# Joining two HBM sums in SBUF instead of by accumulating DMAs

**Trace summary.** How to read it: one execution, slowest core, us unless ns; L and a number is a source line. 1 busy time by engine, 2 the same in 40 slices (tenths; PEclk the granted TensorE clock), 3 DMA queues, 4 the chain that set the end, 5 groups by cost and what they waited for, 6 DMA issues and landing times.

```text
span 2048.5 us, 34944 instructions
## 1 busy us (share of the span) xinstructions
PE 1900.7 (93%) x9240; PEld 979.8 (48%) x9241; DVE 1049.2 (51%) x1971; ACT 989.1 (48%) x1927; POOL 952.0 (46%) x1168
## 2 busy tenths in 40 slices
PE   5499999999999999999999879999999999999995
PEld 4344454444445444544433345555555555555552
DVE  2277778787887787778778315121212222222210
ACT  2157666676666666766667623323232323232331
POOL 3444446666665666656533456133333333333351
PEclk9699999999999999999999989999999999999998
DMA  5322234333433443333334489577777777777779
GB/s 183 89 49 71 73 88 143 102 90 124 116 113 94 136 139 106 91 114 103 106 97 145 162 293 343 147 142 142 142 143 142 140 144 141 143 141 143 142 157 187
DMA packets 154757, 275.05 MB, mean 134 GB/s; under 512 B 28624, under 2 KB 60880, under 8 KB 151568
## 3 DMA queue, kind: packets, MB, share of 16 engines
q0 software_dynamic: 43776, 121.51, 28.0%
q1 hardware_dynamic: 107984, 146.87, 25.1%
q10 hardware_dynamic: 2880, 5.24, 0.7%
HBM read 143.03 MB, written 138.36 MB: 137 GB/s over the span
## 4 chain that ended last, share of the span: by engine, by line
PE 73%; DVE 12%; ACT 4%; DMA 3%; issue 3%; POOL 3%; SPq 1%; DVEq 0%; POOLq 0%; ACTq 0%
PE ps_gu L1633 21%; PE ps_pv L1031 9%; PE ps_exp L1018 7%; PE ps_max L1004 7%; DVE mx L847 7%; PE ps_y L1652 7%; PE ps_misc L926 4%; PE ps_y L1656 4%; PE ps_x L1612 4%; PE ps_misc L914 2%; ACT prob L658 2%; DMA out<-yt 2%; PE ps_misc L940 2%; PE ps_misc L975 1%; PE ps_misc L897 1%
## 5 line engine op out<-in xcount | busy, mean ns | idle before, releaser
L847 DVE TENSOR_REDUCE mx<-ps_max 128x2 f32<-128x1024 f32 x512 | 616.1, 1219 | 167.3 <-PE ps_max L1004 155.1
L658 ACT ACTIVATE prob<-ps_exp 128x512 f32<-128x512 f32 x1024 | 584.5, 598 | 184.0 <-PE ps_exp L1018 164.8
L1018 PE MATMUL ps_exp<-qs,ks 98*128 98x512 bf16 x1024 | 395.6, 387 | 20.9 <-ACT prob L658 16.8
L1633 PE MATMUL ps_gu<-wts_sb,xT 128*128 x1152 | 402.7, 493 | 0.0
L1004 PE MATMUL ps_max<-ks,qs 96*128 96x512 bf16 x1024 | 312.6, 387 | 24.5 <-DVE mx L847 24.4
L1382 POOL DMA_INDIRECT out<-yt,idx x72 | 111.9, 1554 | 457.5 <-ACT yt L1445 444.2
L1530 DVE COPY hT<-ps_h 128x384 f32<-128x384 f32 x88 | 49.1, 558 | 482.4 <-PE ps_h L1642 482.4
L1633 PEld LDWEIGHTS ps_gu<-wts_sb,xT 128*128 128x128 f32 x1152 | 207.3, 190 | 169.1 <-issue 54.7
L1031 PE MATMUL ps_pv<-prob,vs 128*32 128x512 f32 x2048 | 250.9, 608 | 0.0
L1432 ACT ACTIVATE gs<-ps_gu 128x192 f32<-128x192 f32 x176 | 58.0, 330 | 367.6 <-PE ps_gu L1633 367.5
L1018 PEld LDWEIGHTS ps_exp<-qs,ks 98*128 98x128 bf16 x1024 | 100.2, 98 | 201.3 <-ACT prob L658 85.9
(11 more groups left out here) (158 smaller groups left out, 2194.4 us busy)
## 6 DMA issues: line engine op xcount, KB each, us to landing
xt<-rows_by_expert SPq DMA_DIRECT2D x144, 264.5 KB, 2.8
dnr_sb<-in_dnr SPq DMA_DIRECT2D x144, 128.0 KB, 2.5
wts_sb<-in_wts POOLq DMA_DIRECT2D x16, 1024.0 KB, 7.2
qk_parts<-parts POOLq DMA_DIRECT2D x128, 120.0 KB, 3.5
qs<-qk_parts SPq DMA_DIRECT2D x64, 192.0 KB, 3.0
x_sb<-in_x SPq DMA_DIRECT2D x16, 512.0 KB, 4.6
qs<-qk_parts SPq DMA_DIRECT2D x64, 128.0 KB, 3.0
x_plus_memory<-am SPq DMA_DIRECT2D x16, 512.0 KB, 5.3
```

What stands on the lines that cost most here:

```text
L658: act.activation(prob[:, s, q], ps_exp[:, q % 2], ACT.Exp, scale=SCALE).then_inc(s_exp, 1)
L847: dve.tensor_reduce(mx[:, k % 2, 4 * s + 2 * p:4 * s + 2 * p + 2], ps_max[:, p], AX_X, ALU.max).then_inc(s_maxd, 1)
L1018: pe.matmul(ps_exp[:, q % 2], ks[0:ROWS + MROWS, kk, s * P:(s + 1) * P], qs[0:ROWS + MROWS, kk, q], start=True, stop=True).then_inc(s_sc, 1)
L1633: mm = pe.matmul(ps_gu[:, i, 0:2 * I], xT[:, i, d], w, start=(d == 0), stop=(d == DC - 1))
```

**Timings so far.**

| | us |
|---|---|
| median of 3 runs | 2050.66 |
| lowest, highest | 2049.6, 2060.19 |
| the profiled execution's own time | 2050.66 |
| its span in the trace | 2048.5 |
| PE busy | 1900.7 (93%) |
| DVE busy | 1049.2 (51%) |
| ACT busy | 989.1 (48%) |
| POOL busy | 952.0 (46%) |

**Reference program.**

```python
def _L0_ffn_ref(hidden_states, router_w, e_bias, gate_up_proj, down_proj, shared_gate_w, shared_up_w, shared_down_w):
    x = hidden_states.reshape(-1, orig_shape[-1])
    scores = jax.nn.sigmoid(x @ router_w.T)
    _, topk_idx = jax.lax.top_k(scores + e_bias[None, :], TOP_K)      # TOP_K = 4
    ...
    routed, _ = jax.lax.scan(step, jnp.zeros_like(x), (gate_up_proj, down_proj, combine.T))
    shared = jax.nn.silu(x @ shared_gate_w.T) * (x @ shared_up_w.T) @ shared_down_w.T
    return (routed + shared).reshape(orig_shape)
x = L0_attn_x
x = x + _L0_attn_ref(_layernorm(x, axis=-1), ...)
x = x + _L0_ffn_ref(_layernorm(x, axis=-1), ...)
```

**Modification.**

`SUM[0]` becomes a scratch array, and `out` is written once. After the last routed add, GpSimd loads both sums of each 256 rows into SBUF (`load_sums`), in the room of the expert weights, with the loads of two such blocks in flight. For the early rows GpSimd adds the two and stores the result to `out`. For the late rows VectorE adds PSUM and the first sum into `yt`, then the second sum (`late_sum`, in place of ScalarE's copy), and SyncE stores `yt` to `out`. The blocks come in the order of first tiles 20, 0, 2, 22, 4, 6, 24, 8, 26, 10, 12, 28, 14, 16, 30, 18.

```diff
--- before.py
+++ after.py
@@ -1085,7 +1085,7 @@
 
 
 
-def feed_forward(nc, ctx, T, io, keep, scratch, heads):
+def feed_forward(nc, ctx, T, io, keep, scratch, out, heads):
 
 
 
@@ -1101,7 +1101,10 @@
     W = DC * 2 * I + D
     POOL_PADS = 4
     PIECES = [[(0, slice(0, I))], [(2 * P, slice(0, P)), (I, slice(P, I))]]
-    ORDER = list(range(EARLY, NT, 2)) + list(range(0, EARLY, 2))
+    ORDER = []
+    for n in range(EARLY // 2):
+        late = EARLY + 2 * (n * LATE // EARLY)
+        ORDER += [t for t in (late, 2 * n) if t not in ORDER]
     ZERO_ROW = sizes(T)[1]
     own = ExitStack()
     done = heads["done"]
@@ -1136,6 +1139,7 @@
     dnr_sb = lent("dnr_sb", [P, 2, D])
 
     wts_flat = wts_sb[:, :, :].rearrange("p e n -> p (e n)")
+    sums = wts_flat.rearrange("p (o t d) -> p o t d", o=2, d=D)
 
     room = wts_flat[:, (E - 2) * W:(E - 2) * W + NR * (E + 9)]
     big = room[:, 0:NR * E].rearrange("p (j e) -> p j e", e=E)
@@ -1170,8 +1174,11 @@
     s_idx = sem("f_tokens")
     s_yst = [sem(f"f_y_stored{r}") for r in range(4)]
     s_add = [sem(f"f_y_added{i}") for i in range(2)]
-    s_join = [sem(f"f_second_sum_added{n}") for n in range(NT // 2)]
-    s_lst = [sem(f"f_late_y_added{r}") for r in range(4)]
+    s_sl = [sem(f"f_sums_loaded{n}") for n in range(NT // 2)]
+    s_sum = sem("f_early_sums_joined")
+    s_half = sem("f_late_half_sums")
+    s_out = sem("f_early_out_stored")
+    s_lst = [sem(f"f_late_out_stored{r}") for r in range(4)]
     s_spg = sem("f_sp_gate")
     s_plg = sem("f_pool_gate")
     s_acg = sem("f_act_gate")
@@ -1257,6 +1264,11 @@
                 sp.dma_start(dnr_sb[i * IR:(i + 1) * IR, pair.par], dnr_w[bass.ds(e, 1)].rearrange("o p d -> (o p) d")).then_inc(
                     s_dn[pair.par], 16)
 
+        def store_out(pair):
+            for i in range(2):
+                wait(s_y, 2 * pair.h + i + 1)
+                sp.dma_start(out[pair.t[i]], yt[:, pair.slot(i)]).then_inc(s_lst[pair.slot(i)], 16)
+
         def pad(e):
 
             row = sp.value_load(padi[0:1, e:e + 1], min_val=0, max_val=ZERO_ROW)
@@ -1296,6 +1308,8 @@
 
                 after(wait, s_yp, following.h - 1)
                 load_rest(following)
+            if before.exists and before.late:
+                store_out(before)
 
         first = [Pair(h, 0, h) for h in range(2)]
         chain = heads["sync"](sp)
@@ -1303,6 +1317,10 @@
         load_x(first[0])
         load_x(first[1])
         pairs(sp, body)
+        store_out(Pair(H2 - 1, (H2 - 1) // 2, (H2 - 1) % 2))
+        for r in range(4):
+            sp.wait_ge(s_lst[r], 16 * (LATE // 4))
+        sp.wait_ge(s_out, 16 * (EARLY // 2))
 
     def gpsimd(pool):
         def wait(s, n):
@@ -1392,29 +1410,31 @@
         for i in range(2):
             wait(s_add[i], 16 * (NR // 2))
 
+        def load_sums(n):
+            t = ORDER[n]
+            for o in range(2):
+                src = SUM[o][t * P:(t + 2) * P].rearrange("(t p) d -> p t d", p=P)
+                pool.dma_start(sums[:, o, t:t + 2], src).then_inc(s_sl[n], 16)
+
         def join(n):
-
-            rows = slice(ORDER[n] * P, (ORDER[n] + 2) * P)
-            pool.dma_start(SUM[0][rows], SUM[1][rows], accum_op=ALU.add,
-                           max_dma_last_dim=8192).then_inc(s_join[n], 16)
-
-        def add_late(pair):
-            wait(s_join[ORDER.index(pair.t[0])], 16)
-            for i in range(2):
-                wait(s_y, 2 * pair.h + i + 1)
-                pool.dma_start(rows_of(SUM[0], pair.t[i]), yt[:, pair.slot(i)], accum_op=ALU.add).then_inc(s_lst[pair.slot(i)], 16)
-
-        for n in range(LATE // 2):
+            t = ORDER[n]
+            if t >= EARLY:
+                return
+            rows = slice(t, t + 2)
+            pool.tensor_tensor(sums[:, 0, rows], sums[:, 0, rows], sums[:, 1, rows], ALU.add).then_inc(s_sum, 1)
+
+            wait(s_sum, t // 2 + 1)
+            pool.dma_start(out[rows].rearrange("t p d -> p t d"), sums[:, 0, rows]).then_inc(s_out, 16)
+
+        for n in range(len(ORDER)):
+            if n >= 2:
+                wait(s_sl[n - 2], 32)
+            load_sums(n)
+            if n >= 2:
+                join(n - 2)
+        for n in range(len(ORDER) - 2, len(ORDER)):
+            wait(s_sl[n], 32)
             join(n)
-        for m in range(LATE // 2):
-            for n in range(LATE // 2 + 2 * m, min(LATE // 2 + 2 * m + 2, len(ORDER))):
-                join(n)
-            h = H1 + m
-            add_late(Pair(h, h // 2, h % 2))
-        for n in range(len(ORDER)):
-            wait(s_join[n], 16)
-        for r in range(4):
-            wait(s_lst[r], 16 * (LATE // 4))
 
     def scalar(act):
         def x_out(pair):
@@ -1437,9 +1457,6 @@
 
                 if isinstance(pair.h, int) and pair.routed < 2:
                     after(act.wait_ge, s_yst[pair.slot(i)], 16 * pair.q)
-                elif pair.late and pair.h >= H1 + 2:
-
-                    act.wait_ge(s_lst[pair.slot(i)], 16 * ((pair.h - H1) // 2))
                 else:
                     act.wait_ge(s_add[i], 16 * (pair.routed - 1))
                 act.activation(yt[:, pair.slot(i)], ps_y[:, i], ACT.Copy).then_inc(s_y, 1)
@@ -1456,7 +1473,7 @@
             if following.exists:
                 x_out(following)
             last_units(chain, pair, "b")
-            if before.exists:
+            if before.exists and not before.late:
                 y_out(before)
             if before.exists and before.kind == SHARED and not before.late:
                 store(before)
@@ -1469,7 +1486,6 @@
                 act.sem_inc(s_acg, 1)
         x_out(Pair(0, 0, 0))
         pairs(act, body)
-        y_out(Pair(H2 - 1, (H2 - 1) // 2, (H2 - 1) % 2))
 
     def vector(dve):
         steps = [0]
@@ -1566,6 +1582,20 @@
                 after(dve.wait_ge, s_add[i], 16 * (pair.routed - 1))
             dve.tensor_copy(idx[:, 2 * pair.par:2 * pair.par + 2],
                             token[:, 2 * pair.par:2 * pair.par + 2]).then_inc(s_idx, 1)
+
+        def late_sum(pair):
+            n = ORDER.index(pair.t[0])
+            late = pair.h - H1
+            dve.wait_ge(s_yp, pair.h + 1)
+            dve.wait_ge(s_sl[n], 32)
+            for i in range(2):
+
+                dve.wait_ge(s_add[i], 16 * (NR // 2))
+                after(dve.wait_ge, s_lst[pair.slot(i)], 16 * (pair.q - H1 // 2))
+                dve.tensor_tensor(yt[:, pair.slot(i)], ps_y[:, i], sums[:, 0, pair.t[i]], ALU.add).then_inc(s_half, 1)
+            for i in range(2):
+                dve.wait_ge(s_half, 2 * late + i + 1)
+                dve.tensor_tensor(yt[:, pair.slot(i)], yt[:, pair.slot(i)], sums[:, 1, pair.t[i]], ALU.add).then_inc(s_y, 1)
 
         def body(before, pair, following, later):
             if before.exists:
@@ -1591,6 +1621,8 @@
                 onehots()
             if is_at(pair, 7):
                 tables()
+            if before.exists and before.late:
+                late_sum(before)
 
         chain = heads["vector"](dve)
         for name in ("parts", "relu"):
@@ -1600,6 +1632,7 @@
         pairs(dve, body)
         end = Pair(H2 - 1, (H2 - 1) // 2, (H2 - 1) % 2)
         hT_out(end)
+        late_sum(end)
 
     def tensor(pe):
         def transpose_x(pair):
@@ -1700,7 +1733,7 @@
     scratch = {
         "QK": dram("qk_parts", [NU, NH // 2, NQ + 1, PARTS * DH, SEQ], BF16),
         "XM": dram("x_plus_memory", [NU, 2, P, D]),
-        "SUM": [out, dram("second_sum_rows", [T + P, D])],
+        "SUM": [dram(f"sum{i}_rows", [T + P, D]) for i in range(2)],
         "XN2": dram("xn2_rows", [NU, 2, P, D]),
         "XS": dram("rows_by_expert", [zero_row + P, RW]),
     } | {k: v for k, v in a.items() if k.startswith("c_")}
@@ -1709,7 +1742,8 @@
         heads = attention(nc, ctx, T, [a["x"]] + [a[k] for k in INPUTS], {k: a[k] for k in ("sgu", "sdn", "sdnr")},
                           keep, scratch)
         experts = feed_forward(nc, ctx, T, [a["wts"], a["dnr"]], keep,
-                               scratch | {"XN2": scratch["XN2"].rearrange("u t p d -> (u t) p d")}, heads)
+                               scratch | {"XN2": scratch["XN2"].rearrange("u t p d -> (u t) p d")},
+                               out.rearrange("b (s p) d -> (b s) p d", p=P), heads)
         block = ctx.enter_context(nc.Block())
 
         @block.sync
 ...
```

More of the change, by code:

```diff
@@ L1801 @@
     a = {k: nc.dram_tensor(f"in_{k}", v.shape, mybir.dt.from_np(v.dtype), kind="ExternalInput").ap() for k, v in arrays.items()}
-    out = nc.dram_tensor("out", [T + P, D], F32, kind="ExternalOutput").ap()
+    out = nc.dram_tensor("out", [B, S, D], F32, kind="ExternalOutput").ap()
     build(nc, T, a, out)
     r = run_bass_kernel_spmd(nc, [{f"in_{k}": v for k, v in arrays.items()}], core_ids=[0])
-    return r.results[0]["out"][0:T].reshape(B, S, D)
+    return r.results[0]["out"]
```

**Effect.**

| | before | after |
|---|---|---|
| median of 7 runs, us | 2056.99 | 2069.53 |
| lowest to highest, us | 2049.6 to 2060.19 | 2067.16 to 2075.92 |
| span of the profiled execution, us | 2048.5 | 2065.5 |
| GpSimd's first issue of the joining phase, us | 1983.87 | 1980.05 |
| from there to the end of the span, us | 64.6 | 85.5 |

The account below looks back on a forecast made before the run. The prediction took the DMA engines' bytes and rate after 1983.87 us as the bound: 1984 + 71 for 25.2 MB + about 8 for start, last addition and store, less overlap, plus closing, about 2063 us, range 2048 to 2080.

Parts of the forecast that it names:

- Bytes and rate: Joining phase: 25.2 MB of plain copies at 356 GB/s need 71 us, 13 to 16 more than before.
- The rate as a ceiling: Joining phase: plain copies pass at 356 GB/s, the rate of the trace's fullest stretch of them, at a share of 1.04.
- this emptying of the queues: GpSimd's loop: wait, load, add and store in turn leave queues empty between blocks; worse case, about 2080 us.
- The sum: Whole span: 1984 + 71 + about 8 for start, last addition and store, less overlap, plus closing: about 2063 us.
- thought likeliest: Whole time: chances of 0.60 slower, 0.30 within 0.5% and 0.10 faster.
- GpSimd's additions hidden: GpSimd, early rows: ten additions of 2.35 us, 24 us in all, mostly hide behind the loads.
- TensorE and VectorE follow: Late rows: TensorE's and VectorE's late pairs follow the loads; no time of their own is given.
- The other side: Joining phase: plain copies exceed 500 GB/s, 25.2 MB pass in 50 us, time 2038 us; chance of faster 0.10.

**Why the prediction was right in time and partly wrong in mechanism.**

**The main cause.** The change replaces 11.5 MB of accumulating DMAs, which passed at 207 to 222 GB/s, by 25.2 MB of plain loads and stores: to join two sums in SBUF each element is moved three times (two loads, one store), where the accumulating DMA moves an early row once by the profile's count. The copies ran faster, at 326 to 363 GB/s, but not by the factor of 2.2 in bytes, and the phase after the routed adds grew from 64.6 to 85.5 us. A second part of the loss is the loop that keeps only two blocks of 256 rows in flight: the rate dips to between 156 and 300 GB/s again and again. With four or eight blocks in flight the DMA engines moved 394 to 410 GB/s without these dips, and the phase still took 73.5 and 73.1 us. So by the traces about 8.7 of the 20.9 us remain at the full rate and are the price of the bytes (with eight blocks the DMA engines worked for about 68 us after the first issue, before for about 59), and about 12 come from the loop. By whole times the loss of 0.72% shrank to 0.11% with four and 0.46% with eight in flight, that is by 12.5 us, clear of the intervals, and by 5.3 us, with intervals that overlap. The part of the run ahead of the phase varied by up to 12 us between profiled executions, and the traces are one execution of each kernel. It is shown that the loop has a part in the loss, but its size is known only as some 5 to 13 us.

**Bytes and rate (right in direction).** The prediction charged 25.2 MB at 356 GB/s, 71 us, against 55 to 58 us before. The kernel after moved 326 to 363 GB/s from 1990 to 2050 us, so the rate was about right for this kernel, and leaving out 4.2 MB of the loads, with all instructions kept, shortened the phase by 10.1 us.

**The rate as a ceiling (wrong).** The 356 GB/s were taken from a stretch of the kernel before with a DMA share of 1.04 (1260 to 1280 us) as the most that plain copies reach. That stretch was neither the fullest nor at one rate nor of plain copies alone: the 10 us ahead of it passed 373 GB/s, inside it the rate went from 199 to 443 GB/s in slices of 0.5 us, and it held four indirect writes. The kernel after showed about that rate for another reason: GpSimd waits for a landing, issues one block, adds and stores, 5.15 us per early block, and only then looks at the next landing; with two blocks in flight the rate dips in between. With four in flight it was 399 to 410 GB/s and the phase 12 us shorter. The prediction had named this emptying of the queues, but as a worse case that would end at about 2080 us, on top of its sum; in fact it is over half of the phase's loss by the traces, and most of it was hidden in the sum, because the assumed ceiling was too low: 25.2 MB at 405 instead of 356 GB/s would have been 62 us, not 71. So the 71 us came near the time by luck: a rate that was too low stood in for gaps that the sum put at nothing.

The Trainium skill, HBM Reference, section Specifications (TRN2), says that a core streaming alone measures about 425 GB/s, well above its share of 358; the 10 us stretches of up to 410 GB/s here, on one core alone, agree better with that than with the prediction's 356.

**The sum (short by 6 us).** From the first load the prediction counted 71 us for the bytes and 8 for the start, the last addition and the store, 79 us; it took 85.5. The last load landed 75.7 us after the first issue, and the last addition, store and closing took 9.7 us. The phase began at 1980.05 us instead of 1984, within the scatter of that start, which made up for 4 us of it by chance. Hence the span of 2065.5 us beside the 2063 predicted. The time of that execution was 2067.5 us, as it holds 2.0 us outside the span, which the sum left out, and the median was 2069.53. The ratio of 1.0072 is slower by over 0.5%, as thought likeliest.

**GpSimd's additions hidden (partly).** Each took 2.36 us, as predicted from a like one, and 23.6 us in all. They don't add up to the phase, but they do delay the next load. With 4.2 MB fewer and four in flight the phase fell to 67.0 us, not to the 62 to 65 that bytes alone would give, and the chain that ended last ran through GpSimd alone, so its 60 us of work are the next limit.

**TensorE and VectorE follow (right).** VectorE sat idle for 56.0 us in all ahead of its late additions, yet that isn't what cost the time: with the late rows alone through SBUF, the same VectorE and TensorE chain, and the early rows left to accumulating DMAs, the phase took 61.8 us and the whole time was that of before (ratio 0.9997, 0.9972 to 1.0022). That run also has no loop that waits for loads, so of the 23.7 us between it and the full change it shows only that they belong to the early rows.

**The other side (not seen).** For a faster kernel the copies had to exceed 500 GB/s by the prediction's own count; no 10 us stretch of the phase was above 410 in any run.

**What to carry to other kernels.**

Count how often an element crosses a full DMA: here an accumulating transfer at half the rate (207 to 222 against some 405 GB/s) that moves it once beat three plain crossings. Data that has to pass through SBUF anyway is another matter: the late rows here cost the same either way. A DMA share near 1 doesn't say that the rate is at its ceiling: look at the rate in slices of 2 us or less for dips, and try more transfers in flight before taking a rate as the limit. And a queue that is fed by the engine that also does the arithmetic needs enough in flight to cover that arithmetic: here two blocks were too few for a round of 5.15 us, four were enough, and eight gained nothing more.

**What the runs showed of the hardware.**

- The DMA share tells two rates apart badly: from 1990 us on, 0.93 to 1.00 went with 326 to 363 GB/s (two blocks in flight) and 1.02 to 1.04 with 394 to 410 (four and eight). The table in the Trainium skill, DMA: Bandwidth & Descriptors, section Measured, has 341 GB/s for a transfer of 1 MB and 425 for one of 16 MB. Every load here was of 512 KB, and the number in flight made the difference, so no run here shows what the size of a transfer does.
- Accumulating joins from HBM to HBM in rows of 8 KB, with accumulating adds from SBUF, held the DMA engines at a share of 1.01 to 1.08 for only 207 to 222 GB/s (the kernel before, 1990 to 2040 us). The same joins without the addition, beside the same adds from SBUF, passed at 285 to 311 GB/s at a share of 1.04 to 1.07 (2000 to 2020 us).
- A load of 512 KB landed after a median of 6.9 us with two blocks in flight, 11.8 us with four and 20.5 us with eight. From four to eight the rate stayed at 394 to 410 GB/s, so more in flight only waited longer.
